# The scan of a gated linear-attention layer: outputs summed on TensorE, copies of u made by ScalarE, side work re-ordered

**Profiler page.** One profiled execution on the slowest core, in us unless ns is written; L12 is line 12 of the kernel. 1 busy time (PEld: TensorE's weight loads), 2 busy tenths in 40 slices (PEclk: granted clock), 3 DMA queues, 4 the chain that ended last, 5 costly groups with the idle time before them and its releaser, 6 DMA issues. The chain is left out here.

```text
span 8808.3 us, 87476 instructions
## 1 busy us (share of the span) xinstructions
PE 6480.5 (74%) x27344; PEld 4214.1 (48%) x27344; DVE 5165.6 (59%) x7070; ACT 2555.6 (29%) x4568; POOL 2223.1 (25%) x2410
## 2 busy tenths in 40 slices
PE   2888756666666666665988996854427989898799
PEld 1766534444444444443545882322216832222587
DVE  2888856666666666665655322378887743333322
ACT  1222222332323232332432211144421223333121
POOL 0555454554545454552110110100000000000011
PEclk6999877777777777777998997865555578888899
DMA  4333332222222222222121003211102211111200
GB/s 150 117 137 137 133 74 56 65 48 56 65 54 62 54 56 65 54 51 86 43 71 51 29 22 134 72 36 29 29 8 61 58 39 29 39 29 22 103 29 27
DMA packets 626830, 545.37 MB, mean 62 GB/s; under 512 B 460721, under 2 KB 537009, under 8 KB 593329
## 3 DMA queue, kind: packets, MB, share of 16 engines
q1 hardware_dynamic: 626528, 541.45, 21.8%
HBM read 380.02 MB, written 161.35 MB: 61 GB/s over the span
## 5 line engine op out<-in xcount | busy, mean ns | idle before, releaser
L885 POOL TENSOR_TENSOR ffn_hid_low<-ffn_hid,ffn_hid_high 128x512 fp32r<-128x512 f32 x128 | 164.6, 1286 | 3564.6 <-ACT ffn_hid_high L875 3564.6
L297 PE MATMUL proj_acc<-proj_xn,proj_w 128*128 128x512 f32 x3072 | 730.3, 401 | 124.6 <-ACT proj_decay L343 90.2
L2283 PE MATMUL attend_ot<-attend_e,attend_v 128*64 128x512 f32 (+3 forms) x1280 | 679.8, 621 | 93.2 <-ACT attend_e L2310 93.2
L297 PEld LDWEIGHTS proj_acc<-proj_xn,proj_w 128*128 128x128 f32 x3072 | 595.3, 194 | 259.7 <-ACT proj_decay L343 93.2
L390 DVE SCALAR_TENSOR_TENSOR proj_y<-proj_raw,proj_cw,proj_y 128x2048 f32<-128x2048 f32 x144 | 575.5, 3996 | 19.1 <-DVE proj_y L386 3.0
L1907 PE MATMUL csum_sc<-csum_qk 96*128 96x512 f32 (+3 forms) x640 | 289.1, 568 | 395.4 <-ACT csum_e L1931 350.0
L1369 PE MATMUL scan_tr_ps<-scan_idt,scan_U 128*128 128x128 f32 x384 | 154.2, 402 | 432.4 <-DVE scan_U L1559 432.3
L1284 PE MATMUL scan_bc_ps<-scan_stage,scan_ones 128*128 128x512 f32 x512 | 448.9, 976 | 11.8 <-POOL scan_stage L1461 9.4
L1461 POOL TENSOR_TENSOR scan_stage<-scan_X,scan_k 128x384 f32<-128x384 f32 (+3 forms) x448 | 438.1, 1014 | 11.1 <-ACT scan_k L1139 11.1
L938 DVE TENSOR_TENSOR ffn_hid<-ffn_gate,ffn_l 128x512 f32<-128x512 f32 x128 | 88.1, 688 | 582.5 <-PE ffn_l L821 351.8
L1951 DVE TENSOR_REDUCE csum_mx<-csum_sc 128x1 f32<-128x2048 f32 (+15 forms) x256 | 327.4, 1284 | 144.2 <-PE csum_sc L1910 144.1
(11 more groups left out here) (228 smaller groups left out, 15306.7 us busy)
## 6 DMA issues: line engine op xcount, KB each, us to landing
scan_abar<-decays SPq DMA_DIRECT2D x64, 1024.0 KB, 6.3
csum_qk<-qk SPq DMA_DIRECT2D x96, 256.0 KB
cmax_qk<-qk SPq DMA_DIRECT2D x96, 256.0 KB
attend_qk<-qk SPq DMA_DIRECT2D x96, 256.0 KB
proj_beta_rows<-beta SPq DMA_DIRECT2D x16, 1024.0 KB, 8.1
stream_k<-proj_res SPq DMA_DIRECT2D x16, 1024.0 KB, 3.9
stream_beta_k<-proj_resb SPq DMA_DIRECT2D x16, 1024.0 KB, 3.9
stream_beta_v<-proj_resb SPq DMA_DIRECT2D x16, 1024.0 KB, 3.8
```

Of the source, the lines that this page charges most:

```text
L297: mm = pe.matmul(acc[:, (j * TT + t) % 8, :], w[:, u, wh, j, k, :], xn[:, xh, k, t * TOK:(t + 1) * TOK], start=(p == 0 and k == 0), stop=( ...
L885: pool.tensor_tensor(hid_low[:, x % 2, :], hid[:, x % 2, :], hid_high[:, x % 2, :].bitcast(F32), ALU.subtract).then_inc(low_done, 1)
L2283: pe.matmul(ot[:, g % 2, lo:TOK], v[:, u, kt, :], e[:, x % RINGS, lo:TOK], start=(kt == 0), stop=(x == last_of[g])).then_inc(summed, 1)
```

**Old kernel.**

| what | value |
|---|---|
| median of 3 runs | 8813.1 us (8812.46 to 8828.77) |
| the profiled execution | 8810.11 us; its span is 8808.3 us |
| busy over the whole span | PE 74%, DVE 59%, ACT 29%, POOL 25% |

**Computes.**

```
def step(St, inp):
    kt, qt, vt, at, bt = inp
    Sk = einsum('bhij,bhj->bhi', St, kt)
    err = Sk - vt
    Sn = at[..., None] * St - (bt[..., None] * err)[..., None] * kt[:, :, None, :]
    ot = einsum('bhij,bhj->bhi', Sn, qt)
    return (Sn, ot)
```

**Change tried.** The five slots of `OP` are no longer summed by VectorE. TensorE multiplies each by the identity and adds them in PSUM (`sum_outputs`), in the first half of the bank `bc_ps`, and ScalarE's `copy_o` takes them from there. `OP` gets a sixth slot, so that the fifth product of two blocks can lie side by side. The three copies of turned u per block go from VectorE to ScalarE. `spread`, `project_state`, `turn_k`, `turn_back`, `scale_state`, `out_products` and ScalarE's copies get new places in the lists. Three of GpSimd's products in `prepare` become `scale_pq`, with a semaphore of their own, and `stage_products` is split over two blocks.

```
+        OP = sb("OP", [P, SUB_T + 2, SUB_T * 4 * H])
+        o_ps = bc_ps[:, 0:2, :].rearrange("p a x -> p (a x)")
...  # ScalarE: evacuate, body
             act.wait_ge(tr_done, 4 * n + b + 1)
+                if b == 1:
+                    last = copy(u8T[:, :], tr_ps[:, 0:P])
+                elif b == 3:
+                    last = copy(ulT[:, e], tr_ps[:, :].rearrange("p (g i) -> p g i", g=NG))
+                else:
+                    last = copy(u4T[0:64, b // 2], tr_ps[0:64, 0:P])
...
                     if left >= 2:
                         relay_a(it, pu + 1)
+                    evacuate(n, e, 0)
                     if not is_first(p):
-                        for a in range(4):
-                            copy_state(p, a)
+                        copy_state(p, 0)
+                        copy_state(p, 1)
+                        spread(it, pu, 3)
+                    evacuate(n, e, 1)
+                    if not is_first(p):
+                        copy_state(p, 2)
+                        copy_state(p, 3)
                     if left >= 2:
                         spread(it, pu + 1, 0)
-                    if not is_first(n):
-                        copy_o(it, u - 1)
+                    evacuate(n, e, 2)
                     turn_z(n + 1)
-                    evacuate(n, e, 3)
                     if left >= 2:
                         spread(it, pu + 1, 1)
+                    evacuate(n, e, 3)
                 else:
+                    if not is_first(p):
+                        copy_o(it, u - 2)
+                    evacuate(n, e, 0)
                     if left >= 4:
                         relay(it, pu + 2)
+                    if left >= 1:
+                        turn_z(n + 1)
+                    evacuate(n, e, 1)
+                    if left >= 1:
+                        turn_kt(p)
+                        copy_g(it, pu + 1)
+                    evacuate(n, e, 2)
                     if left >= 1:
                         spread(it, pu + 1, 2)
                     copy_o(it, u - 1)
                     if left >= 1:
-                        spread(it, pu + 1, 3)
-                        turn_kt(p)
-                        copy_g(it, pu + 1)
-                        turn_z(n + 1)
                         evacuate(n, e, 3)
...  # TensorE: new function, body
+            def sum_outputs(n, z):
+                pe.wait_ge(op_done, n + 1)
+                pe.wait_ge(oz_done, n + 1)
+                pe.matmul(o_ps, idt[:, :], OP[:, SUB_T + z, :], start=True, stop=False)
+                for s in range(SUB_T):
+                    at = s * 4 * H
+                    mm = pe.matmul(o_ps[:, at:], idt[:, :], OP[:, s, at:], start=False, stop=s == SUB_T - 1)
+                mm.then_inc(o_summed, 1)
...
-                if e == 0 and not is_first(p):
-                    update_state(p, (0, 1))
+                if e == 0:
+                    if not is_first(p):
+                        update_state(p, (0, 1))
+                        spread(it, pu, 3)
+                elif not is_first(p):
+                    pe.wait_ge(bc_evac, 4 * (p + 1) + 2 if left >= 1 else 4 * p + 4)
+                    sum_outputs(n - 2, 1)
                 turn_u(n, e, c, 0)
...
                         update_state(p, (2, 3))
+                    if left >= 2:
+                        spread(it, pu + 1, 0)
                 elif left >= 1:
-                    spread(it, pu + 1, 2)
+                    project_state(it, u + 1, range(4))
+                    turn_k(p, pu)
                 turn_u(n, e, c, 1)
                 if left >= 1:
                     gram_next(it, u, (1,))
                 cross(n, e, z, 1)
+                if e == 0:
+                    project_state(it, u + 1, range(4))
+                elif left >= 1:
+                    spread(it, pu + 1, 2)
                 if left >= 1:
                     gram_next(it, u, (2, 3))
...
+                turn_u(n, e, c, 2)
+                cross(n, e, z, 2)
                 if e == 0:
                     if left >= 2:
+                        spread(it, pu + 1, 1)
+                else:
+                    if left >= 1:
+                        pe.wait_ge(bc_evac, 4 * (p + 1) + 3)
...
+                    sum_outputs(n - 1, 0)
+                    if left >= 1:
+                        turn_back(it, u + 1)
                 if left >= 1:
                     turn_u(n, e, c, 3)
+                    if e == 0:
+                        turn_back(it, u + 1)
                     gram_block(it, u + 1, 0)
+                    gram_block(it, u + 1, 1)
                     cross(n, e, z, 3)
...  # VectorE: body
-                evacuate(n, 0)
+                dve.wait_ge(tr_done, 4 * n + 1)
                 if e == 0 and not first:
                     scale_state(p - 1, 2)
                     scale_state(p - 1, 3)
...
+                if e == 1:
+                    out_products(n - 1, p, c, 0, 1 - z)
                 dve.wait_ge(x_done, 4 * n + 1)
                 solve(n, e, c, z, 1)
...
+                    if left >= 1:
+                        scale_state(p, 0)
+                elif not first:
+                    out_products(n - 1, p - 1, 1 - c, 1, 1 - z)
                 dve.wait_ge(x_done, 4 * n + 2)
                 solve(n, e, c, z, 2)
...
                     mask_next(n, e)
+                    if e == 1:
+                        scale_state(p, 1)
```

More of the change, by code:

```diff
@@ L1350, in turn_k @@
             def turn_k(p, pu):
[L1351 removed]
+                reach(pe, o_copied, 2 * p)
+                if is_first(p):
+                    pe.wait_ge(bc_evac, 6)
                 for g in range(NG):
@@ new lines, in prepare @@
+                after(3)
+                whole = D[:, span(3, 0)].rearrange("p (e a two) h -> p e a two h", e=2, two=2)
+                mul(d8[:, c], whole[:, :, :, 0], whole[:, :, :, 1]).then_inc(pre_step, 1)
+                after(4)
+                mul(d16[:, c], d8[:, c, :, 0], d8[:, c, :, 1]).then_inc(pre_step, 1)
+                after(5)
+                mul(d32[:, c], d16[:, c, 0], d16[:, c, 1]).then_inc(pre_step, 1)
+                pool.wait_ge(bc_evac, 4 * q + 1)
+                mul(K[:, 1:3], K[:, 1:3], D[:, span(0, 1):span(2, 1):5]).then_inc(pre_step, 1)
@@ L1504, in prepare @@
                 mul(tmp[:, 0:2], K[:, 3:6:2], K[:, 0:4:3]).then_inc(pre_step, 1)
-                after(5)
-                whole = D[:, span(3, 0)].rearrange("p (e a two) h -> p e a two h", e=2, two=2)
-                mul(d8[:, c], whole[:, :, :, 0], whole[:, :, :, 1]).then_inc(pre_step, 1)
+                after(7)
                 mul(tmp[:, 2], K[:, 5], K[:, 1]).then_inc(pre_step, 1)
-                after(8)
+                after(10)
                 add(K[:, 1:5:3], K[:, 1:5:3], tmp[:, 0:2]).then_inc(pre_step, 1)
-                after(7)
@@ L1544, in prologue @@
                 pool.wait_ge(init_done, NINIT)
-                stage_products(0, 0)
+                stage_products(0, 0, (1, 2, 3, 4))
                 prepare(0, 0)
-                stage_products(0, 1)
+                for step in range(NOQ):
+                    scale_pq(0, 0, step)
+                stage_products(0, 1, (1, 2, 3))
             def body(it, u, left):
[L1550 to L1553, removed]
+                pu = u // 2
+                if u % 2 == 0:
+                    if left >= 2:
+                        stage_products(it, pu + 1, (4,))
+                    if not is_first(it * PAIRS + pu):
+                        scale_pq(it, pu, 2)
+                    if left >= 2:
+                        prepare(it, pu + 1)
+                else:
+                    if left >= 1:
+                        scale_pq(it, pu + 1, 0)
+                    if left >= 4:
+                        stage_products(it, pu + 2, (1, 2, 3))
+                    if left >= 1:
+                        scale_pq(it, pu + 1, 1)
             run(pool, prologue, body)
@@ L1657, in body @@
                 scale_u(*[U4[:, z, 0].rearrange("p h t -> p t h")] * 2, whole[:, 4 * e + 1], us_scaled)
-                if not first and e == 1:
-                    out_products(c, 0, 1 - z)
-                    out_sum(n - 1, 1 - z)
+                if e == 1:
+                    out_products(n - 1, p, c, 0, 1 - z)
                 dve.wait_ge(x_done, 4 * n + 1)
                 solve(n, e, c, z, 1)
-                evacuate(n, 1)
+                dve.wait_ge(tr_done, 4 * n + 2)
                 dve.wait_ge(us_scaled, 4 * n + 1)
@@ L1675, in body @@
                     mask_next(n, e)
-                if not first and e == 0:
-                    out_products(1 - c, 1, 1 - z)
-                    out_sum(n - 1, 1 - z)
-                if e == 1 and left >= 1:
-                    scale_state(p, 0)
+                    if e == 1:
+                        scale_state(p, 1)
                 dve.wait_ge(x_done, 4 * n + 3)
@@ L1692, in body @@
                     mask_block(it, u + 1)
```

(5 more changed lines are left out.)

109 lines of the change are left out of this document (51 added, 58 removed).

**After the run.** Faster: a run takes 5.8% less time than it did.

The changed kernel takes 8301.7 us (median of 4 runs, 8298.8 to 8312.0) beside 8812.8 of the kernel before: a ratio of 0.9419, 95% interval 0.9402 to 0.9435. The gain is 511 us where 534 were forecast, and the time lies 23 us above the forecast. Over 63 pairs that is 8.1 us a pair instead of 8.5.

The account below looks back on a forecast made before the run. No engine is full; the order of work between solves sets 46.07 us a pair. New gaps sum to 35.0 us plus 13.0 x 0.2 for low clock, 37.6; over 63 pairs 534 us less, 8279 us, range 8075 to 8530.

Parts of the forecast that it names:

- VectorE's 6.4 us a pair and the sums moved: Two `out_sum` (4.70 us) and six copies (1.67) leave VectorE per pair; TensorE gets two sums of 1.86 or 3.34 each.
- The period: Time per pair of blocks in the scan: from 46.07 us to 37.6, counted over 63 pairs.
- Gaps 1 and 3 of e = 1: Between solves in a pair's block e = 1: 3.75 us each at the high clock, instead of 6.52 and 4.81.
- GpSimd's moved work: GpSimd's products, only cut differently, 23.3 us a pair: hidden unless a pair falls below that.
- Gap 4 of e = 1: Last gap of block e = 1: 5.15 us against 7.01, set by TensorE, whose turn begins after u is ready.
- The low level: TensorE at 1.2 instead of 2.4 GHz: 13.0 us more per pair if always low; share 0.2, clock 0.9.
- ScalarE's order: ScalarE's in-order list puts other work ahead of copies of u: 1.3 us a pair, gaps 1 and 2 of e = 1.
- The rival that ScalarE binds: Side work ahead of ScalarE's six copies of u falls wholly in the chain: 47.3 us a pair, 8890 us; chance 0.06.
- Half low: Rival: TensorE's clock stays, half the time low: 41.5 us a pair, 8525 us; chance 0.18.
- all low: Rival: TensorE always at the low clock: 48.0 us a pair, 8935 us; chance 0.04.
- no effect: Rival: the sums were already hidden, so the time stays at 8813 us; chance 0.04.
- waits of VectorE for TensorE right before a solve: Sign expected in VectorE's timeline: its waits before a solve released by TensorE, no longer preceded by a sum; no size given.

Follow-up runs that it names:

- `e2_sums`: The changed kernel with the sums of outputs given back to VectorE, TensorE's sums dropped, copies of u and order kept: 8695.5 us.
- `e1_copies`: The changed kernel with the three copies of turned u per block given back to VectorE, sums and order kept: 8365.1 us.
- `e6_both`: The changed kernel with VectorE also summing the outputs beside TensorE, ScalarE storing VectorE's sum: 8757.5 us.
- `e7_pool_cut`: The changed kernel with GpSimd's products in the scan cut to one element of their last dimension, output not the layer's: 8005.5 us.
- `e4_unrolled`: The changed kernel with the loop over turns written out on all engines: 8177.2 us.
- `e5_before_unrolled`: The kernel before the change with the loop over turns written out: 8780.0 us.
- `e11_unrolled_filled`: `e4_unrolled` with TensorE making the turned k three times, to fill its idle time in gap 2 of e = 1: 8183.7 us.
- `e8_states_first`: The changed kernel with ScalarE's first two state copies of a pair put ahead of its first copy of u in e = 0: 8283.1 us.
- `e10_filled`: `e9_best` with TensorE making the turned k three times, to fill its idle time in gap 2 of e = 1: 8189.1 us.
- `e9_best`: The changed kernel with both the turns written out and ScalarE's first two state copies put ahead of its first copy of u: 8246.1 us.

**Why the prediction was right.**

- **VectorE's 6.4 us a pair and the sums moved.** Right, and decisive (`e2_sums`, `e1_copies`, `e6_both`). A sum took 0.70 + 1.31 us with an overlap, 1.85 from start to end at the high level; 1.86 was put down. TensorE's rows around the start of gap 4 of e = 1, in the pair shown above:

```profile
2467.07 0.70 PE L1312 MATMUL scan_bc_ps<-scan_OP,scan_idt 128*128 128x256 f32 x2
2467.61 1.31 PE L1315 MATMUL scan_bc_ps<-scan_OP,scan_idt 128*128 128x256 f32 x8
2468.76 1.11 PE L1346 MATMUL scan_z_ps<-scan_idt,scan_zT 128*128 128x128 f32 x8
2470.48 0.66 PE L1396 MATMUL scan_tr_ps<-scan_idt,scan_U 128*128 128x128 f32 x4 [0.61 <-DVE scan_U L1636]
```

- **The period.** 36.0 us inside a turn in the rows above, 38.0 over the scan from the measured gain (46.07 - 511/63), 38.3 on average over the 55 pairs of the loop, against 37.6. That these agree so well is in part luck: without a jump a pair takes 36.4, 1.2 less than the forecast, and the jumps, which the forecast did not have, add 2.0. The points that follow give the errors of both signs.
- **Gaps 1 and 3 of e = 1** were priced by mean durations of the earlier trace rows that hide GpSimd: 0.8 and 1.4 us too short. The step said GpSimd's moved work "stays hidden"; VectorE does not wait for it, but the work lengthens VectorE's instructions (`e7_pool_cut`).
- **Gap 4 of e = 1** was put at 5.15 high and 8.25 low; it took 4.31 at the high level and 4.88 on average without a jump. TensorE was through with the sum and `turn_back` before u was ready: in the rows above the last turn waits 0.61 us for VectorE. So the turn does not wait for TensorE there, unless the clock is low.
- **The jump back** was missing from the sum: 2 us a pair (`e4_unrolled`). The trace of before had it, as TensorE's 2.61 us and VectorE's 1.7 to 2.0, at a cost of 2.5 us a jump there (`e5_before_unrolled`).
- **The low level** was charged 13.0 x 0.2 = 2.6 us a pair. The clock was right, 0.89, but much of its low time falls where TensorE isn't the path. Gap 2 of e = 0 in the pair shown above takes 4.28 at a clock of 0.60 (row below), where 4.2 was put down for the high level and 2.3 more for the low one. And `e4_unrolled`, without jumps and at 0.92, has pairs of 36.2 us on average, and a higher clock gave `e11_unrolled_filled` no time. Together with gap 4 this roughly offsets the terms that were too small or missing.

```profile
2478.71:2482.99 4.28, 4.28 (x23) 2.09 (x23) 3.38 (x7) 1.58 (x4) 3.89 (x6) 0.60 0.71 249
```

- **ScalarE's order**, 1.3 us in gaps 1 and 2 of e = 1: no solve there has a wait ahead of it, VectorE's own work ends both gaps. The rival that ScalarE binds fell; the one place in which VectorE waits for it, gap 1 of e = 0, is worth 19 us at most (`e8_states_first`), and nothing where jump and idle time are gone (`e10_filled` 8189.1 beside `e11_unrolled_filled` 8183.7).
- **Half low** and **all low** fell with the clock of 0.89, **no effect** with the time. Most of what was to show it is there: period, the e = 0 gaps, clock over 0.85, sums of 1.9 us. One sign did not come: waits of VectorE for TensorE right before a solve. In 1,500 us of the scan there is one, of 0.4 us; the waits lie further ahead in the gaps, and VectorE's own list stands last.

Left open: why TensorE's stop at the jump is longer with the sums in its list, how much of the gain beyond VectorE's 4.76 us is the clock's, and why the low spells of `e9_best` stay on one gap for 35 pairs while those of `e4_unrolled` wander. No run separated these.

**What to carry to other kernels.**

Work moved off the engine that fills the chain can pay more than its length: 4.76 us of sums on VectorE cost 6.3 us a pair, or 7.2 with TensorE's work kept the same. TensorE's clock rose with the move, but a higher clock by itself bought little or nothing here; price the gaps at both clock levels, and ask of each gap whether TensorE really is its path. A duration averaged over a group hides contention: look at the same operation beside GpSimd's work and away from it before it goes into a sum. And look at what a loop's jump back costs before the change and again after it: here a change to the loop's work made the stop longer.

**What the runs showed of the hardware.**

- At a loop's jump back TensorE stood for 5.0 to 5.9 us and VectorE for 2.4 to 2.7; without the sums in TensorE's list its stop was 1.2 us at most in the same order (`e2_sums`). Writing out the turns, with their 13 jumps, took 124 us off. The Trainium skill, page "Runtime: NRT & Kernel Launch", section "Instruction fetch mechanics", says that a taken branch breaks the sequential prefetch of instructions; the two written-out kernels agree, though no run shows the fetch itself.
- GpSimd's products lengthen a VectorE product of two SBUF operands from 1.21 to 1.93 us (128 x 1024) and from 0.27 to 0.87 (128 x 64), and leave one with a PSUM operand at 0.70. An `out_products` beside GpSimd products of 128 x 32 stayed at 1.21.
- A low spell of TensorE can lock to one place of a loop: the same gap took 6.8 us in 35 pairs in a row, and some 1.3 us of extra work ahead of it made the kernel 57 us faster. The idle time ahead of it, 1.8 us, was the same in pairs without the spell.
